# A two-layer gated cross-attention kernel: filler matmuls left out of six half steps, and two token transposes set into one half step

**Profile.** The page is one execution under the profiler, slowest core; times in us unless marked ns, Lnnn a source line. Parts: engine busy times, 40 slices in busy tenths (PEclk is TensorE's granted clock), DMA queues, the critical chain, the costliest instruction groups (busy, mean ns, idle before and its releaser), DMA issues.

```text
span 696.5 us, 10229 instructions
## 1 busy us (share of the span) xinstructions
PE 668.2 (96%) x3631; PEld 332.2 (48%) x3631; DVE 547.8 (79%) x1204; ACT 416.8 (60%) x538; POOL 161.1 (23%) x244
## 2 busy tenths in 40 slices
PE   8999999999999999999999999999999999999867
PEld 4434433555545455455554555544444444444345
DVE  6888887878889778887888887888597859995284
ACT  1367677764455734557345564367877586767755
POOL 3343334530012220122101221024220311121032
PEclk9999999999999999999999999999999999999999
DMA  6894879324130340304403052031622061200001
GB/s 205 231 306 174 239 238 276 107 52 136 44 76 1 95 124 13 77 1 121 108 1 77 22 130 79 22 102 73 156 63 63 31 153 46 64 3 18 1 10 52
DMA packets 39907, 65.97 MB, mean 95 GB/s; under 512 B 5616, under 2 KB 14320, under 8 KB 39856
## 3 DMA queue, kind: packets, MB, share of 16 engines
q1 hardware_dynamic: 38352, 64.13, 33.8%
q10 hardware_dynamic: 1504, 1.18, 0.6%
HBM read 37.51 MB, written 26.48 MB: 92 GB/s over the span
## 4 chain that ended last, share of the span: by engine, by line
PE 78%; DVE 9%; ACT 8%; issue 3%; POOL 1%; DMA 1%; DVEq 0%; ACTq 0%; POOLq 0%
PE psO L932 15%; PE psS L894 14%; PE psX L824 8%; PE psT L918 8%; PE psX L996 6%; PE psX L997 4%; PE psX L998 4%; PE psX L971 4%; PE psX L844 4%; ACT pt L1184 4%; DVE mx L1436 3%; PE psX L951 2%; PE psX L1051 2%; DVE am L1613 1%; PE psX L1043 1%
## 5 line engine op out<-in xcount | busy, mean ns | idle before, releaser
L1184 ACT ACTIVATE pt<-psT 128x1024 f32<-128x1024 f32 x250 | 255.6, 1022 | 194.6 <-PE psT L918 193.0
L1436 DVE TENSOR_REDUCE mx<-psS 128x1 f32<-128x512 f32 x512 | 325.2, 680 | 45.4 <-PE psS L894 45.3
L894 PE MATMUL psS<-ks,qs 48*128 48x512 f32 x512 | 141.4, 497 | 2.2 <-DVE mx L1436 2.1
L932 PE MATMUL psO<-pt,vg 128*32 128x512 f32 x1024 | 136.4, 605 | 0.3 <-ACT pt L1184 0.3
L894 PEld LDWEIGHTS psS<-ks,qs 48*128 48x128 f32 x512 | 56.0, 183 | 120.4 <-issue 63.9
L918 PE MATMUL psT<-qs,ks 50*128 50x512 f32 x500 | 110.3, 409 | 2.1 <-ACT pt L1184 1.5
L1583 DVE SCALAR_TENSOR_TENSOR xs<-psX,coef,xs 128x256 f32<-128x256 f32 x128 | 61.8, 483 | 28.6 <-PE psX L998 24.9
L692 POOL TENSOR_SCALAR lnw<-mv 128x4 f32<-128x4 f32 x14 | 3.2, 227 | 258.5 <-DVE mv L1318 258.5
L673 POOL TENSOR_TENSOR parts<-qf,parts 128x512 fp32r<-128x512 f32 x30 | 38.3, 1278 | 96.5 <-ACT parts L1126 96.4
L996 PE MATMUL psX<-moeh,xh 128*128 128x512 f32 x128 | 58.1, 454 | 0.0
L918 PEld LDWEIGHTS psT<-qs,ks 50*128 50x128 f32 x500 | 50.2, 185 | 14.0 <-ACT pt L1184 9.4
(11 more groups left out here) (151 smaller groups left out, 771.9 us busy)
## 6 DMA issues: line engine op xcount, KB each, us to landing
ks<-kd SPq DMA_DIRECT2D x62, 192.0 KB, 3.7
qs<-qd SPq DMA_DIRECT2D x62, 192.0 KB, 4.6
kd<-parts SPq DMA_DIRECT2D x15, 512.0 KB, 3.3
qd<-parts SPq DMA_DIRECT2D x15, 512.0 KB, 2.9
kd<-parts SPq DMA_DIRECT2D x16, 256.0 KB, 3.5
qd<-parts SPq DMA_DIRECT2D x16, 256.0 KB, 3.5
ctxb<-in_ctxT SPq DMA_DIRECT2D x7, 512.0 KB, 5.6
hh<-in_w SPq DMA_DIRECT2D x2, 1024.0 KB, 6.5
```

The lines of the kernel that those rows point to most:

```text
L894: mm(psS[:, i % 3, :], qs[at:at + KR, 2 * g + a, k * P:(k + 1) * P], ks[at:at + KR, 2 * g + a, :], start=True, stop=True).then_inc(pe_s, 1)
L932: i = mm(psO[32 * j:32 * j + 32, :], vg[:, p % 2, k, g * GH + j, :], pt[:, s % RING, j, :], start=k == 0, stop=k == NT - 1, tile_position= ...
L1184: a(pt[:, G % RING, 2 * half:2 * half + 2, :], t_home(n("T")), ACT.Exp, scale=SCALE).then_inc(a_exp, 1)
L1436: v.tensor_reduce(mx[:, w // GH % 2, r, col:col + 1], psS[:, i % 3, :], AX.X, ALU.max).then_inc(v_max, 1)
```

**Timings so far.**

| what | value |
|---|---|
| median of three runs | 700.66 us (699.12 to 700.92) |
| the profiled execution's own time | 698.31 us |
| span of the profiled execution | 696.5 us |
| PE busy | 668.2 us, 96% of the span |
| DVE, ACT, POOL busy | 79%, 60%, 23% |
| mean granted TensorE clock | 1.000 |
| chain that ended last | PE 78%, DVE 9%, ACT 8%, issue 3% |

**Reference program.**

```python
# x, ctx: (4, 512, 256); 16 heads of 16; two layers
x = x + tanh(g_xattn[0]) * L0_xattn(layernorm(x), ctx, ctx)
x = x + tanh(g_ffn[0])   * L0_moe(layernorm(x))    # router, best 2 of 8 experts
x = x + tanh(g_xattn[1]) * L1_xattn(layernorm(x), ctx, ctx)
x = x + tanh(g_ffn[1])   * L1_ffn(layernorm(x))    # quantised weights and activations, gelu
return x
# xattn: q, k, v projections; softmax(q k^T / 4) v per head; output projection
# moe: logits = tokens @ router_w.T + router_b; softmax; top 2; weighted sum of the two experts' products
```

**Modification.** The second token transpose (`XT` of the second half of the columns) of periods 1 to 4 goes from half step 13 to half step 12, ahead of the transposes of the maxima. The `FILL` pieces of two products each in half step 13 of periods 1 to 4, in half step 31 of period 0 and in half step 0 of period 1 are left out: 12 products in all. `XH` stays in half steps 13 and 14, and the router in 14.

```diff
         if l == 0:
-            pair(p, 12, "XT")
+            pair(p, 12, "XT", step=0)
             pair(p, 13, "XH")
             put(p, 14, ("RT", ()), ("R1", ()))
...
     put(0, 5, ("FILL", (2, 0)))
-    put(0, 31, ("FILL", (2, 1)))
-    put(1, 0, ("FILL", (2, 1)))
     for p in range(1, NP):
-        for s in (13,) if p <= B else (18,) if p == B + 1 else (14, 18) if p == B + 2 else (15, 18):
+        for s in () if p <= B else (18,) if p == B + 1 else (14, 18) if p == B + 2 else (15, 18):
             put(p, s, ("FILL", (3 if s == 18 else 2, 1)))
```

**Outcome.** The edit hardly moved the run time (-0.35%).

| | before | after |
|---|---|---|
| median of 20 runs | 700.53 us (698.45 to 702.42) | 697.57 us (696.18 to 700.17) |
| ratio | 1 | 0.9965, 95% interval 0.9954 to 0.9976 |
| the profiled execution: time, span | 698.31, 696.5 us | 697.27, 695.5 us |
| mean granted TensorE clock of that execution | 1.000 | 0.995 |

The changed kernel is 0.35% faster, 1.7 to 3.2 us by the interval; the forecast was 2.4 us. The lines of its program stand two lower than before (L855 for L857, and so on).

What follows compares the result with a forecast made beforehand. PE, busy 96% of the span, was taken to bound the kernel where the change acts. 2.1 us from half step 13 and 0.25 us at the seam summed to 2.35 us, giving 698.3 us, range 696.8 to 700.3 us.

Steps and rivals of the forecast that it cites:

- The filler holds PE for 0.53 us: Half step 13 of periods 1 to 4: leaving out the fill saves its 0.53 us slot four times, 2.1 us.
- The move itself: Periods 1 to 4: ACT reads the second transpose about 2 us earlier, taking away the wait before the router's products.
- The exponential of half step 13: Periods 1 to 4: scores and their exponential come about 0.5 us later, which the value products there should hide.
- The wait of 0.35 us for vg: Wait for DVE's vg before the maxima's transpose passes to the second token transpose, which needs the same bank.
- The seam of periods 0 and 1: Score products into psT wait for ACT's exponential until 114.57, so leaving out both fills gives about 0.25 us.
- The way to a slower end: Holes at the seam lower the granted clock: 5.9 us more, about 704.3 us; slower by over 0.3% had chance 0.11.

**Why the prediction came out where it did.**

The main cause: in half steps 13 to 16 of periods 1 to 4 the work hung on ACT's read-out of the second token transpose, and the filler products stood behind that transpose. The move brings the read-out 1.92 us earlier (227.12 for 229.04, on the time axis of the first trace of the kernel before), and with that PE is what limits this stretch, so that the slot of the filler becomes time. The gains were read from the starts of the exponentials on ACT, which agree to 0.05 us between two traces of the unchanged kernel. With the fillers of half step 13 left out alone these periods gained nothing (0.02 us the other way, within the scatter); with the move alone they gained 0.83 us; with the whole change 3.14 us. So about 2.3 us, 0.58 in each period, are the fillers' slots, to be had only with the move, and 0.8 us the move's own. With the move and these fillers left out, but the two fillers at the seam kept, the gain was 2.99 us, by which the slots come to 2.2 us.

That the time fell by 2.45 us where 2.4 us were forecast is in part luck: the forecast left out the 0.8 us of the move, counted 0.25 us at the seam that did not come, and about 0.7 us of the 3.14 gained do not show in the time.

The steps of the forecast:

- The filler holds PE for 0.53 us, and 4 times that is gained. The size of the slot was right: behind the move, leaving it out gave 0.57 to 0.58 us in each period, and 0.53 to 0.56 with the seam's fillers kept. The reason was half right: the forecast said that without the move part of the slot would become a wait. All of it did.
- The move itself was priced at nothing beyond taking that wait away. This is the term that was mis-sized. It is worth 0.06 us in period 1 and about 0.26 us in each of periods 2 to 4, since the queue of ACT (read-out, high parts, normalised rows, exponential) starts earlier and PE then waits less for it two and three half steps later: the transposes of half step 15 start 0.11 us earlier, and before the projection of half step 16 PE waited 0.32 us for ACT, and 0.16 us with the move. The forecast followed the read-out only to the router's products. The four half steps were put at 2.1 us and brought 3.14.
- The exponential of half step 13 was to come about 0.5 us later without harm. It came 0.43 to 0.44 us later, and the shift was gone at half step 14.
- The wait of 0.35 us for vg was to pass from the maxima's transpose to the second token transpose. It did, to the hundredth.
- The seam of periods 0 and 1 was to give 0.25 us. This step failed: with those two fillers alone left out, the exponentials behind the seam came not 0.01 us earlier. The products into psT started 0.10 us earlier, after a wait that the trace now puts down to the DMA of the maxima and to the exponential, and took 0.10 us longer. In the trace of the kernel before the filler had hidden that wait.
- The way to a slower end, holes at the seam that let the clock fall there, did not come: the clock was 1.00 with PE busy 5.37 of 6.00 us. (Its price adds up to 698.3 and 5.9, so 704.2 us, where the forecast had 704.3.) The clock did fall near the end of the kernel, but in the unchanged kernel as well: 700.44 us with the fall and 698.05 without it, on one chip.

The time by the ratio, 2.45 us less, is smaller than the 3.14 us that the traces show in periods 1 to 4. The interval of 1.7 to 3.2 us holds both. A clock that falls more often near the end with the change would fit the difference: the mean clock was 0.9948 over 20 executions of the changed kernel and 0.9971 over 25 of the unchanged one, and at the same clock of 0.995 the two took 697.37 and 700.59 us on average, 3.2 us apart. But the 25 were timed later, with the experiments, and the stretch behind the last exponential took between 44.3 and 46.4 us in seven traces, with both ends of that range from the unchanged kernel. So it stays open whether the change brings this.

**What to carry to other kernels.**

Time that an engine spends on filler is a saving only if what comes behind it is ready earlier; follow the result that the next work needs, through every engine that handles it, until the shift has lasted two or three steps, and not only to the first wait. Two edits can be worth nothing and 0.8 us alone and 3.1 us together, so try the enabling one first and don't drop the other on its own result. When single executions differ by 2 us in a stretch that the change does not touch, compare instruction by instruction with the other trace, and not by the spans.

**What the runs showed of the hardware.**

The granted clock near the end differs from one execution of the same program to the next. PE waits there for ACT twice, 1.44 and 2.98 us, with some 6 us of products between; in the first trace of before the products behind the second wait ran at the full clock; in the second trace, after waits of 1.45 and 2.97 us, they ran at half of it. The lines are first those of the first trace's timeline, then those of the second's:

```profile
676.55 1.03 PE L1051 MATMUL psX<-w2q,hqt 128*128 128x256 bf16 x8 [2.98 <-ACT hqt L1249]
...
678.16 1.29 PE L1043 MATMUL psX<-identf,hh 128*128 128x128 f32 x8
```

```profile
676.60 1.86 PE L1051 MATMUL psX<-w2q,hqt 128*128 128x256 bf16 x8 [2.97 <-ACT hqt L1249]
...
679.11 2.10 PE L1043 MATMUL psX<-identf,hh 128*128 128x128 f32 x8
```

The same eight products take 1.03 us at 2.4 GHz and 1.86 us at 1.2 GHz, after the same wait to 0.01 us. The granted clock between 676 and 680 us was 1.00 in the first trace and 0.50 in the second, and the stretch behind the last exponential took 44.34 and 46.39 us. The Trainium skill, in "TensorE: Matmul & The Clock Gate", section "What's actually happening", says that the clock follows how busy TensorE has been and that the point at which it changes varies from one time to the next; the two traces agree, as the clock fell in one of them alone.

A small DVE operation can last as long as a large one of POOL. In the changed kernel's timeline:

```profile
232.18 1.29 POOL L755 TENSOR_TENSOR xl<-xnt,xh 128x512 fp32r<-128x512 f32 x1 [1.13 <-ACT xh L1159]
232.22 1.30 DVE L1500 TENSOR_TENSOR rt<-rt,rsm 128x32 f32<-128x32 f32 x1
```

and in that of before, where the DVE operation came first:

```profile
232.58 0.19 DVE L1502 TENSOR_TENSOR rt<-rt,rsm 128x32 f32<-128x32 f32 x1
...
232.79 1.29 POOL L757 TENSOR_TENSOR xl<-xnt,xh 128x512 fp32r<-128x512 f32 x1 [1.12 <-ACT xh L1161]
```

A subtraction of 128x32 took 0.19 us when it started ahead of POOL's, and 1.30 us, until 0.05 us after POOL's end, when it started 0.04 us behind it. The Trainium skill, in "SBUF — State Buffer", section "Who interferes with whom", says that a DVE instruction with two SBUF inputs contends with a GpSimd instruction that reads SBUF, and that the later one blocks until the first is done; the trace agrees (1.30 us for 0.19). The change made this happen in periods 2 to 4 (1.28 to 1.30 us), and the row maxima behind it still came in time: the weight loads of the next scores stood idle for 0.17 us, as in the kernel before. In period 1 the block was there before the change, with 0.57 us. With the fillers of half step 13 left out alone it lasted 0.86 us there, again until 0.05 us after POOL's end, and took back what PE had gained.
